# Head sums of a linear attention moved to TensorE, with halves added first, and all engine lists rewritten

**Profile.** The page is one execution under the profiler, slowest core; times in us unless marked ns, Lnnn a source line. Parts: engine busy times, 40 slices in busy tenths (PEclk is TensorE's granted clock), DMA queues, the critical chain, the costliest instruction groups (busy, mean ns, idle before and its releaser), DMA issues.

```text
span 123.2 us, 2015 instructions; the slowest of 8 cores (120.1 to 123.2 us)
## 1 busy us (share of the span) xinstructions
PE 96.3 (78%) x706; PEld 88.8 (72%) x706; DVE 83.0 (67%) x162; ACT 67.3 (55%) x181; POOL 67.2 (55%) x90
## 2 busy tenths in 40 slices
PE   5966299789608937964778989799999999999900
PEld 5942276769508936953667879799999999999900
DVE  0072299969999999979998997879945972100110
ACT  1225307997077216516689788688577533644320
POOL 4044069989996891587447658446643614521020
PEclk9999959999975699999999999999999999999995
DMA  1669971000000000000000000000000100100101
GB/s 62 121 146 320 274 264 72 6 0 0 0 0 3 0 3 0 5 0 3 0 0 0 0 5 0 0 0 0 5 0 0 43 5 5 43 0 0 48 0 48
DMA packets 3452, 4.56 MB, mean 37 GB/s; under 512 B 368, under 2 KB 2160, under 8 KB 3440
## 3 DMA queue, kind: packets, MB, share of 16 engines
q1 hardware_dynamic: 2864, 3.88, 10.4%
q10 hardware_dynamic: 576, 0.52, 1.8%
HBM read 3.88 MB, written 0.52 MB: 36 GB/s over the span
## 4 chain that ended last, share of the span: by engine, by line
PE 32%; DVE 10%; ACT 3%; POOL 3%; issue 3%; POOLq 1%; DVEq 0%; ACTq 0%
PE ffn_ps L965 7%; PE ffn_ps L963 7%; PE misc_ps L985 6%; PE qkv_ps L965 4%; PE qkv_ps L963 4%; DVE xn L774 2%; DVE attn_ps L729 2%; PE ffn_ps L939 2%; PE qkv_ps L939 1%; ACT attn_sq L574 1%; POOL arg_mid L404 1%; DVE gate_act L794 1%; POOL rstd_mid L410 1%; DVE gate_act L787 1%; PE misc_ps L845 1%
## 5 line engine op out<-in xcount | busy, mean ns | idle before, releaser
L841 PE MATMUL ffn_ps<-ident 128*128 128x128 f32 x138 | 20.3, 300 | 2.2 <-POOL ident L373 1.5
L841 PEld LDWEIGHTS ffn_ps<-ident 128*128 128x128 f32 x138 | 19.1, 214 | 3.1 <-POOL ident L373 1.5
L302 POOL TENSOR_TENSOR kv_prods<-qkv_sb 128x1024 f32<-128x1024 f32 x4 | 11.4, 2847 | 3.9 <-DVE qkv_sb L695 3.9
L610 ACT ACTIVATE h_act<-ffn_ps,columns_sb 128x256 f32<-128x256 f32 x21 | 9.9, 473 | 6.1 <-PE ffn_ps L965 6.0
L963 PE MATMUL ffn_ps<-gate_act_hi,h_hi 128*128 128x256 f32 x44 | 11.8, 295 | 0.0
L884 PE MATMUL attn_ps<-w_prods,ident 128*128 128x128 f32 x48 | 8.0, 321 | 4.5 <-DVE attn_u L743 4.5
L334 POOL TENSOR_TENSOR gate_act_lo<-gate_act,gate_act_hi 128x256 fp32r<-128x256 f32 x10 | 7.5, 754 | 7.0 <-ACT gate_act_hi L598 3.8
L334 POOL TENSOR_TENSOR h_act_lo<-h_act,h_act_hi 128x256 fp32r<-128x256 f32 x11 | 8.1, 741 | 5.8 <-DVE h_act_hi L799 4.1
L884 PEld LDWEIGHTS attn_ps<-w_prods,ident 128*128 128x128 f32 x48 | 7.4, 234 | 5.3 <-DVE attn_u L743 4.7
L965 PE MATMUL ffn_ps<-gate_act_lo,h_hi 128*128 128x256 f32 x44 | 11.2, 283 | 0.0
L963 PE MATMUL ffn_ps<-h_act_hi,h_hi 128*128 128x256 f32 x40 | 10.2, 284 | 0.0
(11 more groups left out here) (128 smaller groups left out, 303.3 us busy)
## 6 DMA issues: line engine op xcount, KB each, us to landing
h_full<-in_h_t SPq DMA_DIRECT2D x2, 1024.0 KB, 15.9
xs<-in_x ACTq DMA_DIRECT2D x4, 128.0 KB, 7.9
f_full<-in_f_t SPq DMA_DIRECT2D x1, 512.0 KB, 14.1
out<-x SPq DMA_DIRECT2D x4, 128.0 KB, 1.8
w_sb<-in_w SPq DMA_DIRECT2D x1, 320.0 KB, 12.0
wqk_sb<-in_wqk SPq DMA_DIRECT2D x1, 256.0 KB, 4.1
rows_sb<-in_rows SPq DMA_DIRECT2D x1, 134.0 KB, 8.8
columns_sb<-in_columns SPq DMA_DIRECT2D x1, 8.5 KB, 5.1
```

Source lines behind the costliest of these rows:

```text
L302: compute.tensor_tensor(kv_prods[:, t % KV_RING, :].rearrange("p (e d h) -> p e d h", d=HD, e=HD), k_ap, v_ap, ALU.mult).then_inc(kv_prods ...
L610: nc.scalar.activation(act_full[name][:, p % 2, j, :], ffn_bank(name, p, j), ACT.Gelu, scale=scale[:, j:j + 1]).then_inc(full_ready[name], 1)
L841: nc.tensor.matmul(ffn_ps[:, FFN_BANKS - 1, 0:PT], ident[:, :], ident[:, :], start=True, stop=True)
```

**Starting point.**

| what | value |
|---|---|
| median of 3 runs | 124.87 us (123.95 to 126.98) |
| the profiled execution's own time | 124.99 us |
| its span on the slowest core | 123.2 us (cores 120.1 to 123.2) |
| TensorE matmul busy | 96.3 us, of which `keep_clock` 20.3 us (69 matmuls, two records each) |
| VectorE busy | 83.0 us; its copy that rounds a weight 2.4 us |
| ScalarE busy | 67.3 us; four table loads 5.1 us, two copies that round weights 3.8 us |
| GpSimd busy | 67.2 us; its key-value products 11.4 us (4), its query products 8.1 us (4) |

**Reference program.**

```python
def _L0_attn_ref(x, Wq, Wk, Wv, lambda_params, g1, g2, g3, W1, W2):   # 16 heads of 8
    xn = _rms(x, g1)
    Q, K, V = ...                                   # xn @ W.T, reshaped to (b, s, 16, 8)
    pQ = jax.nn.elu(Q)
    pK = jax.nn.elu(K)
    Q1, Q2 = jnp.split(pQ, 2, axis=-1)
    K1, K2 = jnp.split(pK, 2, axis=-1)
    kv1 = jnp.einsum('bshe,bshd->bsed', K1, V) * SCALE
    kv2 = jnp.einsum('bshe,bshd->bsed', K2, V) * SCALE
    w1 = jnp.einsum('bshe,bsed->bshd', Q1, kv1)
    w2 = jnp.einsum('bshe,bsed->bshd', Q2, kv2)
    attn = w1 - lmb * w2
    attn = (1.0 - LAMBDA_INIT) * _rms(attn, g2)     # over each head
    attn = attn.reshape(b, s_len, E)
    attn = _rms(attn, g3) + attn                    # over the token
    h = jax.nn.gelu(jnp.einsum('bse,fe->bsf', attn, W1), approximate=False)
    return jnp.einsum('bsf,ef->bse', h, W2) + attn

# the whole layer
x = x + _layernorm(_L0_attn_ref(_layernorm(x), ...))
x = x + _layernorm(_L0_ffn_ref(_layernorm(x), ...))  # gate silu(f1)*f2, h1, h2 (512 wide), down to 128
```

**Patch.** The layout of keys and values is turned so that the head is outermost. TensorE sums the key-value products over the heads with identity matmuls into PSUM, for a pair of tiles at once; before that VectorE or GpSimd adds the first eight heads to the last eight. The query products read the sums from PSUM, and TensorE sums them whole for all tiles; the factor lambda goes onto the second half of the queries. The token norm becomes one factor (ScalarE) and one product a pair. The copies that round the weights become DMAs from SBUF to SBUF. The gate's two matmul results share a bank, all eight banks form one pool, and all lists are rewritten. Of the 69 matmuls of `keep_clock` 30 stay.

```diff
-    KV_RING = 2
-    MISC_BANKS = 2
-    FFN_BANKS = 3
+    KV_RING = 4
+    KV_HALVED = (0, 1, 2, 3, 4, 5, 6, 7,)
+    W_HALVED = ()
+    BANKS = 8
     W_RING = 4
...
         def take_kv_products(engine, compute, t):
             p = t // PAIR
             engine.wait_ge(elu_ready, p + 1)
             if t >= KV_RING:
-                engine.wait_ge(kv_ready, t - KV_RING + 1)
-            k_ap = qkv_sb[:, t, E:QK].rearrange("p (e h) -> p e h", h=H)[:, :, None, :].broadcast_to([PT, HD, HD, H])
-            v_ap = qkv_sb[:, t, QK:].rearrange("p (d h) -> p d h", h=H)[:, None, :, :].broadcast_to([PT, HD, HD, H])
-            compute.tensor_tensor(kv_prods[:, t % KV_RING, :].rearrange("p (e d h) -> p e d h", d=HD, e=HD),
-                                  k_ap, v_ap, ALU.mult).then_inc(kv_prods_ready[t], 1)
+                engine.wait_ge(kv_ps_ready, (t - KV_RING) // PAIR + 1)
+            k_ap = qkv_sb[:, t, E:QK].rearrange("p (h e) -> p h e", h=H)[:, :, :, None].broadcast_to([PT, H, HD, HD])
+            v_ap = qkv_sb[:, t, QK:].rearrange("p (h d) -> p h d", h=H)[:, :, None, :].broadcast_to([PT, H, HD, HD])
+            compute.tensor_tensor(kv_prods[:, t % KV_RING, :].rearrange("p (h e d) -> p h e d", d=HD, e=HD),
+                                  k_ap, v_ap, ALU.mult
+                                  ).then_inc(kv_prods_ready[t] if t in KV_HALVED else kv_pair_ready[p], 1)
+        def kv_bank(p):
+            return bank("kv", p)[:, 0:PAIR * KV].rearrange("p (t g) -> p t g", g=KV)
+        def take_kv_halves(engine, compute, t):
+            engine.wait_ge(kv_prods_ready[t], 1)
+            half = KV * H // 2
+            first, second = kv_prods[:, t % KV_RING, 0:half], kv_prods[:, t % KV_RING, half:]
+            compute.tensor_tensor(first, first, second, ALU.add).then_inc(kv_pair_ready[t // PAIR], 1)
...
+        def take_second_queries(engine, compute, p):
+            engine.wait_ge(elu_ready, p + 1)
+            engine.wait_ge(lambda_ready, 1)
+            second = qkv_sb[:, pair(p), E // 2:E]
+            compute.tensor_scalar(second, second, minus_lambda, None, ALU.mult).then_inc(q_ready[p], 1)
         def take_w_products(engine, compute, t):
-            engine.wait_ge(kv_ready, t + 1)
+            engine.wait_ge(kv_ps_ready, t // PAIR + 1)
+            engine.wait_ge(q_ready[t // PAIR], 1)
             if t >= W_RING:
-                engine.wait_ge(attn_ready, t - W_RING + 1)
+                engine.wait_ge(attn_ready[(t - W_RING) // PAIR], PAIR)
             q_ap = qkv_sb[:, t, 0:E].rearrange("p (e h) -> p e h", e=HD)[:, :, :, None].broadcast_to([PT, HD, H, HD])
-            kv_ap = kv_sb[:, t, :].rearrange("p (e d) -> p e d", d=HD)[:, :, None, :].broadcast_to([PT, HD, H, HD])
+            kv_ap = kv_bank(t // PAIR)[:, t % PAIR, :].rearrange("p (e d) -> p e d", d=HD)[:, :, None, :].broadcast_to([PT, HD, H, HD])
             compute.tensor_tensor(w_prods[:, t % W_RING, :].rearrange("p (e h d) -> p e h d", e=HD, h=H),
-                                  q_ap, kv_ap, ALU.mult).then_inc(w_prods_ready[t], 1)
+                                  q_ap, kv_ap, ALU.mult).then_inc(w_prods_ready, 1)
...
-        def take_token_gains(engine, compute, p):
+        def take_tokens(engine, compute, p):
+            engine.wait_ge(token_factor_ready, p + 1)
             engine.wait_ge(attn_2_ready[p], 1)
-            engine.wait_ge(gains_ready, 2)
-            compute.tensor_tensor(attn_2g[:, pair(p), :], attn_2[:, pair(p), :],
-                                  token_gain[:, None, :].broadcast_to([PT, PAIR, E]), ALU.mult
-                                  ).then_inc(attn_2g_ready[p], 1)
+            compute.tensor_tensor(attn_3[:, pair(p), :], attn_2[:, pair(p), :], token_factor[:, pair(p), :], ALU.mult
+                                  ).then_inc(attn_3_ready[p], 1)
...
+            for n in names:
+                sp.wait_ge(w_loaded[n], 16)
+                sp.dma_start(w_hi[n][:, :].bitcast(f32), w_full[n][:, :]).then_inc(w_hi_ready[n], 16)
...
+            constants(); scales(); rstd("in", 0); rstd("in", 1); rstd("in", 2); gains(); rstd("in", 3); kv_products(2)
+            second_queries(1); kv_halves(5); heads(0); token_rstd(0); tokens(0); centre_w23(); kv_halves(7)
+            rstd("attn", 0); token_rstd(1); rstd("mid", 0); token_rstd(2); tokens(2); low("gate", 0, 0)
+            rstd("attn", 1); low("gate", 0, 1); rstd("mid", 1); heads(3); low("h1", 0, 3); token_rstd(3)
+            rstd("attn", 2); low("gate", 1, 1); low("gate", 1, 0); rstd("mid", 2); rstd("ffn", 0); low("h1", 1, 0)
+            rstd("attn", 3); low("h1", 1, 3); rstd("mid", 3); rstd("ffn", 1); low("h1", 2, 0); low("h1", 2, 2)
+            low("gate", 3, 0); low("gate", 3, 1); low("h1", 3, 2); rstd("ffn", 2); rstd("ffn", 3)
...
+            def token_factors(p):
+                if p == 0:
+                    act.wait_ge(gains_ready, 2)
+                    act.wait_ge(small_ready, 3)
+                act.wait_ge(tok_rstd_ready, p + 1)
+                for t in tiles(p):
+                    last = nc.scalar.activation(token_factor[:, t, :], token_gain[:, :], ACT.Identity, bias=ones_col[:, 0:1],
+                                                scale=tok_rstd[:, t:t + 1])
+                last.then_inc(token_factor_ready, 1)
...
+            elu_exp(1); rests(0); elu_exp(2); copy_qkv(7); elu_exp(3); rests(1); rests(2); squares(0); head_rstd_of(0)
+            token_squares(0); token_factors(0); squares(1); load_table(GELU_AND_TANH); mlp_gelu(0)
+            load_table(EXP_AND_LN); head_rstd_of(1); block_squares(0); squares(2); token_squares(1); mid_squares(0)
+            head_rstd_of(2); token_factors(1); token_squares(2); copy_attn_3t(1); token_factors(2)
+            load_table(GELU_AND_TANH); mlp_gelu(1); tanh(0, 0); tanh(0, 1); tanh(0, 2); tanh(0, 3); high("gate", 0, 0)
+            block_squares(1); mlp_gelu(2); high("gate", 0, 1); high("gate", 0, 2); high("gate", 0, 3); squares(3)
+            mid_squares(1); load_table(EXP_AND_LN); head_rstd_of(3); load_table(GELU_AND_TANH); gelu("h1", 0, 0)
...
+            gain_centre(); statistics_in(0); statistics_in(1); statistics_in(2); statistics_in(3); lambda_products()
+            copy_x_t(1); copy_x_t(3); copy_x_t(2); elu(0); kv_products(0); kv_products(1); kv_halves(0); kv_halves(1)
+            lambda_sum(); elu(1); second_queries(0); kv_products(3); w_products(0); w_products(1); kv_halves(3)
+            elu(2); kv_halves(2); kv_products(5); kv_products(4); head_sums(0); gain_heads(0); flag(); w_products(2)
+            kv_halves(4); w_products(3); elu(3); scale_w3(); w23_sum_of(); second_queries(2); w_products(4)
+            copy_attn_3t(0); kv_products(7); head_sums(1); w_products(5); kv_products(6); kv_halves(6)
+            second_queries(3); gain_heads(1); heads(1); block_residual(0); gain_heads(2); head_sums(2); w_products(6)
+            heads(2); tokens(1); normalise_mid(0); w_products(7); xn2_high(0); xn2_low(0); copy_attn_3t(2); silu(0, 0)
+            gate(0, 0); silu(0, 1); silu(0, 2); silu(0, 3); gate(0, 1); gate(0, 2); gate(0, 3); block_residual(1)
+            low("gate", 0, 3); head_sums(3); low("gate", 0, 2); gain_heads(3); normalise_mid(1); xn2_high(1)
+            xn2_low(1); high("h1", 0, 0); high("h1", 0, 1); low("h1", 0, 0); low("h1", 0, 1); high("h1", 0, 2)
+            high("h1", 0, 3); low("h1", 0, 2); silu(1, 0); gate(1, 0); silu(1, 1); gate(1, 1); silu(1, 2); gate(1, 2)
+            silu(1, 3); gate(1, 3); high("gate", 1, 1); tokens(3); block_residual(2); low("gate", 1, 2)
+            high("gate", 1, 0); low("gate", 1, 3); copy_attn_3t(3); normalise_mid(2); final(0); low("h1", 1, 1)
+            xn2_high(2); low("h1", 1, 2); xn2_low(2); high("h1", 1, 3); silu(2, 0); gate(2, 0); silu(2, 1); silu(2, 2)
+            gate(2, 1); gate(2, 2); high("gate", 2, 1); block_residual(3); low("gate", 2, 2); low("gate", 2, 0)
+            low("gate", 2, 1); silu(2, 3); gate(2, 3); normalise_mid(3); low("gate", 2, 3); xn2_high(3); xn2_low(3)
+            high("h1", 2, 0); final(1); low("h1", 2, 1); high("h1", 2, 2); silu(3, 0); gate(3, 0); high("h1", 2, 3)
+            low("h1", 2, 3); silu(3, 1); gate(3, 1); high("gate", 3, 1); silu(3, 2); silu(3, 3); gate(3, 2)
+            gate(3, 3); high("gate", 3, 3); low("gate", 3, 2); low("gate", 3, 3); low("h1", 3, 0); high("h1", 3, 1)
+            low("h1", 3, 1); high("h1", 3, 2); low("h1", 3, 3); final(2); final(3)
...
+            def kv_sums(p):
+                wait_bank_read(pe, "kv", p)
+                pe.wait_ge(kv_pair_ready[p], PAIR)
+                heads_left = H // 2 if PAIR * p in KV_HALVED else H
+                first = PAIR * p % KV_RING
+                parts = kv_prods[:, first:first + PAIR, :].rearrange("p t (h g) -> p t h g", h=H)
+                for h in range(heads_left):
+                    last = nc.tensor.matmul(kv_bank(p), ident[:, :], parts[:, :, h, :], start=(h == 0),
```

(171 more changed lines are left out.)

308 lines of the change are left out of this document (100 added, 208 removed), and 8 rows, old and new, of the table FFN_USES.

**Forecast.** VectorE was taken to bound the attention part: 21.9 us removed, products and smaller operations added, net 3.7 to 10.4 us less, then about 1 us of subtractions; likeliest about 6 us less, 118.5 us, range 113.5 to 124.

**Outcome.** The edit saved 12.8% of the run time.

The changed kernel takes 109.85 us (107.91 to 110.69, 4 runs) beside 124.41 us of the kernel before (123.95 to 126.98) on the same chip: ratio 0.872, 95% interval 0.847 to 0.897. Two of the changed kernel's four runs, the profiled one among them, are in a slower state, and the ratio is taken with the other two (107.91 and 109.10 us). The profiled execution took 110.69 us, its span on the slowest core, core 3, is 108.9 us (cores 104.1 to 108.9).

A forecast was written before the change was run, and what follows sets the result against it.

The forecast's parts named there:

- VectorE bounds the stretch ahead of the feed-forward part: Attention part: VectorE is the full engine from about slice 8 to 21, TensorE only from slice 26.
- work taken from it moves the rest forward: Feed-forward part waits for VectorE's attention lists, so removing VectorE work there brings TensorE's full stretch forward.
- fifteen products cost 4.9 to 11.6 us more than eight: VectorE's attention products: 11.6 us more at today's 1756 and 1587 ns, 4.9 us more at 1210 ns.
- The condition for the low price: VectorE's products fall to 1210 ns if they are slow because GpSimd multiplies beside them; GpSimd keeps one of eight.
- VectorE's list becomes 3.7 to 10.4 us shorter: Attention part, net: 21.9 us removed from VectorE against added products, half additions, token products and small moved operations.
- the forecast's 6: Whole kernel: the likeliest gain, about 6 us, taken as the middle, giving 118.5 us.
- the other terms: VectorE's attention part: removed reductions 9.7 and 3.8 us, token operations 6.0, weight copy 2.4; added halves 3.6, token products 3.
- nine more low-part subtractions cost about 1 us: After attention: VectorE gets 4.6 us of subtractions at 506 ns, mostly where TensorE is full, so counted about 1 us.
- ScalarE comes out even: ScalarE loses two weight copies but gains table loads and token factors; taken as even.
- TensorE's head sums fall where it is idle: TensorE's added head sums fall into its idle time; no cost was counted.
- The rival: Products stay slow, sums' round trips idle VectorE near 1 us a pair, feed-forward stalls TensorE: about 129 us; slower 0.15.

**Why the prediction was wrong: right in its direction, less than half in its size.**

The prediction was 118.5 us, about 6 us less; the kernel took 109.85 us, 14.6 us less.

The main cause: before, VectorE stood waiting for GpSimd, mostly inside operations that look busy in the profile. On core 7, up to the end of the first `xn_lo` (the last thing that the first gate matmuls wait for), eight stretches of its list took longer than the same operations take elsewhere: two elu operations 2.23 and 2.81 us (0.68 undisturbed), the weight copy 1.75 (0.68), key-value products 2.83 and 1.75 (1.22), a query product 2.70 (1.22), two token operations 3.86 (0.61), a one-element subtraction 1.04 (0.15); 12.5 us too much in all. On six other cores the stretching adds up to 9.9 us, and VectorE is openly idle for another 3.6 us until GpSimd has scaled a weight; the change gives that scaling to VectorE, where it takes 0.68 us. After the change none on core 7 is stretched, and its list is 15.2 us shorter (32.7 against 47.9 us): 12.5 us of stretching, 1.8 us of undisturbed work and 1 us of idle time. The gain of 14.6 us is these 15 us; the part behind, about 60 us, kept its length.

That it is this wait, and not GpSimd's load or VectorE's count of elements, was tried on both kernels. With GpSimd's eight products moved to VectorE and nothing else changed, the kernel before took 123.01 us beside 124.67 us, although VectorE got eight products more, 9.7 us at their undisturbed 1.21 us: the stretching fell to 1.1 to 1.3 us on the eight cores. With four additions that nobody uses in GpSimd's idle time the changed kernel took 114.19 us; with fills of nearly the same length there, which read nothing, 107.73 us. The Trainium skill, "SBUF — State Buffer", section "Who interferes with whom", says that a VectorE instruction with two SBUF inputs contends with a GpSimd instruction that reads SBUF, not with one that only writes it. The runs agree: two products took 5.63 us beside additions and 2.36 us beside fills, and products with one operand in PSUM kept 1.2 us each beside additions.

Taking GpSimd out of the way was not enough, as the 123.01 us show: VectorE then has more large products to do, seven in the changed kernel. Room for them came from the head sums on TensorE: with these back on VectorE as reductions the changed kernel took 116.76 us. The halves are part of that: with TensorE summing all sixteen heads itself it took 114.31 us, and VectorE waited 1.9 to 2.6 us for three of the pairs' sums.

Point by point:

- That VectorE bounds the stretch ahead of the feed-forward part, and that work taken from it moves the rest forward: right. The first `xn_lo` moved by 13 to 16 us on the eight cores, the time by 14.6 us.
- That fifteen products cost 4.9 to 11.6 us more than eight, of which the forecast took the middle: mis-sized, the first step that failed. The condition for the low price, that products are slow only beside GpSimd, stood in the prediction and was fulfilled. They cost 6.4 us more on the profile's core, where one still took 3.00 us, and 4.7 us on core 7, which has no such stall.
- That VectorE's list becomes 3.7 to 10.4 us shorter: the step that failed most. The sum sought GpSimd's effect in the products only and put it at nothing for every operation that stays. The untouched elu operations alone gave 2.1 us on the profile's core (four, from 1213 to 687 ns) and the one-element subtraction 0.9 us, and the trace of before already showed elu at 2.81 us and at 0.68 us for one shape, a spread that the mean of 1213 ns hides. On core 7 the 9 us between the forecast's 6 and the measured 15 are the elu operations (3.7), the products (3.6), idle time (1.0) and the subtraction (0.9); the other terms nearly cancel. On the six cores with the open wait more of it is idle time and less of it the elu operations.
- That nine more low-part subtractions cost about 1 us: not seen; from the first `xn_lo` to the end it was 0.5 us less on core 7.
- That ScalarE comes out even and that TensorE's head sums fall where it is idle: little loss was seen on core 7, but TensorE was close. Each pair's sum at 1.95 us fits, at 3.74 us it stalls VectorE, and on core 3, where TensorE's granted clock was 0.72 from 23 to 29 us, VectorE waited 0.84 us for it.
- The rival, products that stay at 1.6 to 1.8 us and a round trip of 1 us a pair: the query products ran at 1.2 us with 0.1 us of waiting right ahead of them in all.

How the 14.6 us divide among the weights' DMA, the token step and the order of the lists was not settled one by one. With the weights rounded on the engines again the changed kernel took 111.58 us, of which the copy itself is about 0.6 us; the token step and the lists were not tried alone.

**What to carry to other kernels.**

Before adding up what a change saves on VectorE, spread each group's mean by single instruction: the same shape at 0.7 and 2.8 us, as here, can be a wait inside the instruction, and removing its cause pays on every operation that was held, also on those that the change doesn't touch. Look at more than one core: the same wait was a stretched copy and elu on one core and open idle time on six. Work that a second engine does "for free" can cost the first one as much as doing it alone. Put an operand in PSUM, or use GpSimd for short or write-only work, where VectorE's list sets the time.

**What the runs showed of the hardware.**

A near tie decides per core. In the profiled execution of the changed kernel VectorE's third key-value product and GpSimd's only one start within 0.1 us of each other; GpSimd's record is the earlier one, by 0.03 us, on all eight cores, so the trace does not show what decides. VectorE, core 3:

```profile
19.15 3.00 DVE L292 TENSOR_TENSOR kv_prods<-qkv_sb 128x1024 f32<-128x1024 f32 x1
22.08 2.34 DVE L328 TENSOR_TENSOR w_prods<-qkv_sb,ps 128x1024 f32<-128x1024 f32 x2
```

TensorE, core 3:

```profile
23.43 5.44 PE L889 MATMUL ps<-w_prods,ident 128*128 128x128 f32 x32 [2.01 <-DVE w_prods L328]
```

On core 3 VectorE's takes 3.00 us (GpSimd's 1.96), on core 7 it takes 1.22 (GpSimd's 3.06). On cores 0 and 3 VectorE lost, and they are the two slowest, 108.1 and 108.9 us against 104.1 to 106.2. With TensorE summing all sixteen heads VectorE lost the tie on seven cores (3.00 us) and won it on one (1.22); there it made no difference, since VectorE had to wait for TensorE's longer sum anyway. The query products are 1.7 us later on core 3 than on core 7; TensorE, idle for 2.01 us by then, was granted 0.72 of its clock from 23 to 29 us (1.2 GHz for part of it), where core 7 had 1.00, and its sums took 5.44 us instead of 3.81. The idle time ahead does not tell when the clock falls: on core 0 TensorE had been idle for 2.70 us and kept 1.00, with sums of 3.81 us. The first `xn_lo` ends 3.3 us later on core 3 than on core 7.
